# A graph block on eight cores: the 512 wide activations kept turned, the degrees of all pairs spread by TensorE, a new order of work, and two first loads issued by ScalarE

## The chip, the cores and the metric

The kernel runs on all 8 cores of one Trainium2 chip. Each core does 16 of the 128 graphs with all the weights, and no core talks to another. The time is the device time of the slowest core in microseconds (us). Where this text says PE, DVE, ACT, POOL and SP, it means the engines TensorE, VectorE, ScalarE, GpSimd and SyncE. "PEld" is TensorE's weight load.

## What is computed

For each graph there are 128 nodes with 256 features (x) and an adjacency matrix adj (128x128, non-negative, zero where there is no edge). Four blocks follow each other, each with a residual and a layer norm:

```
x = layernorm(x + gcn(x, adj))        # three times adj @ (x @ W) + b, relu after the first two
x = layernorm(x + hyper(x, adj))
x = layernorm(x + attention(x, adj))  # rows weighted by a softmax over the nodes
x = layernorm(x + diffusion(x, adj))  # three hops with exp(leaky(edge)) * adj, rows divided by their sums
```

The change is in the second block. With H = (adj != 0), w = adj's first row, D = 1/(H w) for each node and B = 1/(nodes of a hyperedge), it computes

```
K  = H B H^T                            # 128x128, symmetric
h  = relu(D * (K @ (x @ W1^T)) + b1)    # 128 x 512: the 512 wide activations
h  = layernorm(h) * gamma + beta
y  = D * (K @ (h @ W2^T)) + b2;  out = y + x
```

## The kernel before, in words

Every core takes its 16 graphs as 8 pairs (`G = 2`, pairs 0 to 7). A pair goes through some 28 steps on PE, and nearly each of them leaves its result in one of 8 PSUM banks, from which ACT and DVE make the operands of the next. Products are done in three matmuls: `mm3` multiplies hi by hi, hi by lo and lo by hi, where ACT copies the rounded part (`_hi`) and DVE subtracts it to get the rest (`_lo`). So L577, L578 and L579 (L591 to L593 in the changed kernel) are the lines of most matmuls, L1030 that of most `_lo` parts on DVE, and L810 that of all copies on ACT. Two helper steps, `nodes_mix` (L592) and the turns (`turn`, a matmul with `ident`), are plain float32 matmuls.

The order of the work is written out by hand: `PE_PLAN`, `ACT_PLAN`, `DVE_PLAN`, `POOL_PLAN` and `SP_PLAN` give each step of each pair a number, and `in_order` (L277) sorts an engine's steps by it. The numbers only set the order. What starts a step are the semaphores in `after` and the engine's turn. Pairs overlap: while pair 3 is in its second block, pair 6 is in its first. `take` (L554) hands PE the eight banks in turn, and waits until the step that used the bank eight takes ago has been read.

The steps of the second block, for pair p:

- `k` (L675) makes K and the sums H w in one bank, and ACT's `k` copies both to `kdeg`. DVE's `deg_floor`, `deg_rec` and `degree` make `deg_inv`, a column for each graph.
- `kx` (L684) gives (K x)^T, split into `kxT` hi and lo.
- `widen` (L690), for each of the two graphs g: `kxT` is the operand that is loaded into the array, `hyp_w1T` streams by, 512 wide. The result lies with nodes on the partitions, 128 x 512.
- `h_pre_` (L1093, DVE) multiplies by `deg_inv` and adds b1 as a row. `relu` (L890, ACT) follows in place, and `stats_h` (L1102, DVE) and `moments_lnh` take mean and variance of the rows.
- `turn_h` (L696, PE): four turns of 128x128 for each graph, since the next product needs h with features on the partitions. `hT_hi_` and `hT_lo_` split the turned h.
- `narrow` (L703): h @ W2^T, 12 matmuls of 256 columns for each graph. `s_` (L1112, DVE) scales by the row's 1/std, which POOL's `root` makes. `mix` multiplies by K, and `r1` (L1121, DVE) multiplies by `deg_inv` and adds.

At the start PE first runs `WARM_UP` = 9 matmuls of `ident` (L797) and then "fills" of three (L571), which nobody reads. Two of the six fills are at the very end. POOL does half of the `h1_lo` and `h2_lo` parts of the first block (pairs 4 to 7, L1310 and L1315). SP issues all loads and stores.

## Time and profile before

| | |
|---|---|
| median of 3 runs | 226.32 us (226.11 to 226.57) |
| the profiled execution | 225.47 us |
| its slowest core's span | 223.7 us (cores 222.6 to 223.7 us) |
| busy on that core | PE 215.3, PEld 204.9, DVE 161.5, ACT 145.2, POOL 124.0 us |
| granted clock of TensorE, mean | 0.994 to 1.000 |

The profiled execution takes 1.8 us more than the span from its first to its last instruction, and stands 0.85 us below the median. A page of the profile shows busy times, a chain of the work that ended last, groups of instructions by line and form, and DMA issues. The trace can be asked for a timeline, for waits, and for busy times by stretch.

### The profile page before, as it was taken

The page shows a single profiled execution, that of the slowest core. Times are in us where ns is not written, and L with a number is a line of the kernel's source. Part 1 is how long each engine was busy: PE and PEld are TensorE (multiplying, and loading weights), DVE is VectorE, ACT ScalarE, POOL GpSimd, SP SyncE. Part 2 cuts the span into 40 slices and gives each one's busy share as a digit, 9 for nine tenths or more (in the row PEclk, how much of TensorE's full clock was granted, in tenths as well). Part 3 has the DMA queues.
Part 4 walks back from the last instruction along what each step waited for, and adds up shares of the span by engine and source line. Part 5 has one row for each costly group of instructions (what it writes and reads, how often), then busy time and mean ns, then how long its engine had stood idle before and what let it go on. Part 6 is the DMA issues. An engine that isn't in the chain of part 4 may idle for free.

```text
span 223.7 us, 5137 instructions; the slowest of 8 cores (222.6 to 223.7 us)
## 1 busy us (share of the span) xinstructions
PE 215.3 (96%) x1592; PEld 204.9 (92%) x1592; DVE 161.5 (72%) x513; ACT 145.2 (65%) x339; POOL 124.0 (55%) x227
## 2 busy tenths in 40 slices
PE   7899999999999999999999999999999999999990
PEld 7897999999999999999999999999999999998980
DVE  0444548479565769759899877967879788996894
ACT  3347678677498458565758656755668588786740
POOL 2113576994985979874544793560375616254433
PEclk9999999999999999999999999999999999999998
DMA  4979448010000000000000000000000010011112
GB/s 109 234 208 293 95 121 254 14 47 0 3 0 0 4 0 0 4 0 0 0 4 1 3 0 0 4 1 0 3 0 23 29 47 0 4 48 48 50 47 94
DMA packets 9022, 10.03 MB, mean 45 GB/s; under 512 B 930, under 2 KB 7588, under 8 KB 8996
## 3 DMA queue, kind: packets, MB, share of 16 engines
q1 hardware_dynamic: 8996, 9.71, 15.4%
q8 instruction: 13, 0.21, 0.4%
q14 instruction: 13, 0.11, 0.2%
HBM read 7.61 MB, written 2.10 MB: 43 GB/s over the span
## 4 chain that ended last, share of the span: by engine, by line
PE 83%; issue 5%; DVE 4%; DMA 3%; POOL 2%; SPq 1%; ACT 0%; POOLq 0%; DVEq 0%
PE bank L577 19%; PE bank L578 18%; PE bank L579 18%; PE bank L592 9%; PE bank L700 3%; PE bank L715 3%; DMA x_in<-in_x 3%; PE bank L585 3%; PE bank L783 2%; PE bank L681 2%; PE bank L777 2%; PE bank L733 1%; DVE x L1164 1%; PE bank L615 1%; PE bank L741 1%
## 5 line engine op out<-in xcount | busy, mean ns | idle before, releaser
L1320 POOL TENSOR_SCALAR ln_var_eps<-ln_mean_var 128x2 f32<-128x2 f32 x31 | 7.1, 230 | 42.4 <-DVE ln_mean_var L1022 41.8
L838 ACT ACTIVATE x<-x,ln_shift,ln_rstd 128x256 f32<-128x256 f32 x48 | 26.3, 598 | 6.6 <-POOL ln_shift L1328 6.5
L1323 POOL TENSOR_TENSOR ln_rstd<-ln_var_eps,neg_half 128x2 f32<-128x2 f32 x31 | 22.3, 719 | 2.6
L577 PE MATMUL bank<-w_hop_hi,x3T_hi 128*128 128x256 f32 x64 | 19.0, 296 | 0.4 <-DVE x3T_lo L1030 0.4
L577 PE MATMUL bank<-w2c_hi,hT_hi 128*128 128x256 f32 x64 | 18.9, 296 | 0.0
L579 PE MATMUL bank<-w_hop_hi,x3T_lo 128*128 128x256 f32 x64 | 18.0, 281 | 0.0
L1016 DVE BATCH_NORM_STATS2 ln_stats<-x 128x6 f32<-128x256 f32 x48 | 17.8, 413 | 0.2
L578 PE MATMUL bank<-w_hop_lo,x3T_hi 128*128 128x256 f32 x64 | 17.9, 280 | 0.0
L579 PE MATMUL bank<-w2c_hi,hT_lo 128*128 128x256 f32 x64 | 17.9, 279 | 0.0
L578 PE MATMUL bank<-w2c_lo,hT_hi 128*128 128x256 f32 x64 | 17.9, 279 | 0.0
L1099 DVE SCALAR_TENSOR_TENSOR h_act<-bank,deg_inv,hyp_b_row 128x512 f32<-128x512 f32 x16 | 11.9, 742 | 7.6 <-issue 5.9
L577 PE MATMUL bank<-hyp_w1T_hi,kxT_hi 128*128 128x512 f32 x32 | 13.5, 422 | 0.0
L810 ACT ACTIVATE hT_hi<-bank 128x512 fp32r<-128x512 f32 x16 | 9.5, 592 | 5.6 <-PE bank L700 5.4
L577 PEld LDWEIGHTS bank<-w_hop_hi,x3T_hi 128*128 128x128 f32 x64 | 12.1, 189 | 0.9 <-issue 0.8
L579 PE MATMUL bank<-hyp_w1T_hi,kxT_lo 128*128 128x512 f32 x32 | 12.6, 395 | 0.0
L578 PE MATMUL bank<-hyp_w1T_lo,kxT_hi 128*128 128x512 f32 x32 | 12.6, 395 | 0.0
L1118 DVE SCALAR_TENSOR_TENSOR h_w<-bank,lnh_rstd,hyp_shift 128x256 f32<-128x256 f32 x16 | 7.5, 477 | 6.5 <-PE bank L579 6.2
L1344 POOL TENSOR_TENSOR alphaT<-e_exp,adjT 128x256 f32<-128x256 f32 x8 | 6.4, 799 | 10.5 <-ACT e_exp L947 10.5
L578 PEld LDWEIGHTS bank<-w_hop_lo,x3T_hi 128*128 128x128 f32 x64 | 12.1, 189 | 0.1
L577 PEld LDWEIGHTS bank<-w2c_hi,hT_hi 128*128 128x128 f32 x64 | 12.1, 189 | 0.1
L578 PEld LDWEIGHTS bank<-w2c_lo,hT_hi 128*128 128x128 f32 x64 | 12.1, 189 | 0.1
L579 PEld LDWEIGHTS bank<-w2c_hi,hT_lo 128*128 128x128 f32 x64 | 12.0, 188 | 0.0
(180 smaller groups left out, 830.1 us busy)
## 6 DMA issues: line engine op xcount, KB each, us to landing
x_in<-in_x SPq DMA_DIRECT2D x8, 256.0 KB, 4.3
out<-y SPq DMA_DIRECT2D x7, 256.0 KB, 2.2
adjT<-in_adjT SPq DMA_DIRECT2D x8, 128.0 KB, 7.0
x<-in_w SPq DMA_DIRECT2D x3, 256.0 KB, 6.9
qkv<-in_w_hop SPq DMA_DIRECT2D x2, 384.0 KB, 6.1
y_pair<-in_hyp_w2T SPq DMA_DIRECT2D x1, 512.0 KB, 9.8
h_act<-in_hyp_w1T SPq DMA_DIRECT2D x1, 512.0 KB, 9.4
bk_rows<-in_dif_bk SPq DMA_DIRECT2D x1, 384.0 KB, 4.2
```

The lines of the kernel that those rows point to most:

```text
L577: mm(dst, lhsT[0], rhs[0], start=start, stop=False)
L578: mm(dst, lhsT[0], rhs[1], start=False, stop=False)
L579: return mm(dst, lhsT[1], rhs[0], start=False, stop=stop)
L585: last = turn(dst[:, at:at + N], src[:, g, c * P:(c + 1) * P], ident[:])
L592: last = mm(dst[:, at:at + N], src[:, g, c * P:(c + 1) * P], mix[:, g, 0:N], start=True, stop=True)
L810: return nc.scalar.activation(dst, src, ACT.Copy)
L838: nc.scalar.activation(buf[p][:, g, :], buf[p][:, g, :], ACT.Identity, bias=shift[n][p][:, g:g + 1], scale=rstd[n][p][:, g:g + 1]).then_in ...
L1016: v.bn_stats(stats[n][p][:, g, :], src).then_inc(stated[n].sem, 1)
L1099: v.scalar_tensor_tensor(h_act[p][:, g, :], bank_of(f"widen{g}", p)[:, 0:DH], deg_inv[p][:, g:g + 1], hyp_b1_row[:], ALU.mult, ALU.add).th ...
L1118: v.scalar_tensor_tensor(h_w2[p][:, g, :], bank_of(f"narrow{g}", p)[:, 0:F], rstd["lnh"][p][:, g:g + 1], hyp_shift[:], ALU.mult, ALU.add). ...
L1320: gp.tensor_scalar(var_eps[n][p][:], mean_var[n][p][:, :, 1], EPS, None, ALU.add).then_inc(averaged[n].sem, 1)
L1323: gp.tensor_tensor(rstd[n][p][:], var_eps[n][p][:], neg_half[:], ALU.pow).then_inc(rooted[n].sem, 1)
```

## The change

In the second block:

1. `degree_row` (PE, L778 in the changed kernel): two turns of `deg_inv`, spread over 128 columns, put each node's D into a bank along the columns. `k_scale` (DVE, L1183) multiplies `kdeg` by it. So D is in K's columns both for `kx` and for `mix`; `r1` becomes a plain addition.
2. `widen` swaps its operands. Slices of `hyp_w1T` are loaded, `kxT` streams by, 256 wide (both graphs), 24 matmuls for a pair where there were 12 of 512. The result has features on the partitions already, so `turn_h` is gone (8 turns for a pair). b1 is a column now, and ACT's `relu` reads the bank itself with it as its bias, so `h_pre_` is gone.
3. With nodes no longer on the partitions, `stats_h` and `moments_lnh` are gone. Instead `w2c` gets two columns of ones, so that `narrow` is 258 wide and gives each node's sum; ACT squares h (`square`), DVE adds the four quarters (`add_squares`), PE turns the sum (`turn_q`, two turns), DVE reduces it (`mean_square`) and takes the mean (`mean_off_`), and POOL makes variance and root in four steps (`root_h`).

At the start: `ax`, `h1` and `s2` of pair 0 are split into two parts with signals of their own, ACT issues the loads of `w1` and `vec_cols`, and all six fills stand ahead of `h1` of pair 0. All `h1_lo` and `h2_lo` are on DVE. All five plans have new numbers.

```diff
             def kx(p):
-                after(pe, k_sb, p)
+                after(pe, k_scaled, p)
...
-            def widen(g, p):
-                bank = take(f"widen{g}", p)
+            def widen(half, p):
+                bank = take(f"widen{half}", p)
                 pe.wait_ge(*lo_made["hyp_w1T"])
                 after(pe, kx_lo, p)
-                rows_by(bank[:, 0:DH], kxT[p], hyp_w1T, g).then_inc(widen_ps.sem, 1)
-
-            def turn_h(g, p):
-                bank = take(f"turn_h{g}", p)
-                after(pe, relu_sb, p, g + 1)
-                for h in range(HC):
-                    last = turn(bank[:, h * N:(h + 1) * N], h_act[p][:, g, h * P:(h + 1) * P], ident[:])
-                last.then_inc(hT_ps.sem, 1)
+                for i in range(HC // 2):
+                    h = half * (HC // 2) + i
+                    for c in range(FC):
+                        last = mm3(bank[:, i * G * N:(i + 1) * G * N], part(hyp_w1T, ALL, c, slice(h * P, (h + 1) * P)),
+                                   part(kxT[p], ALL, c, ALL, ALL), start=(c == 0), stop=(c == FC - 1))
+                last.then_inc(widen_ps.sem, 1)
+
+            def turn_q(p):
+                bank = take("turn_q", p)
+                after(pe, squares_added, p)
+                for g in range(G):
+                    last = turn(bank[:, g * N:(g + 1) * N], h_act[p][:, 0, g * N:(g + 1) * N], ident[:])
+                last.then_inc(q_ps.sem, 1)
...
+            def degree_row(p):
+                bank = take("deg", p)
+                after(pe, deg_done, p)
+                for g in range(G):
+                    last = turn(bank[:, g * N:(g + 1) * N], deg_inv[p][:, g:g + 1].to_broadcast([P, P]), ident[:])
+                last.then_inc(deg_ps.sem, 1)
...
-            def relu(g, p):
-                after(act, h_pre, p, g + 1)
-                nc.scalar.activation(h_act[p][:, g, :], h_act[p][:, g, :], ACT.Relu).then_inc(relu_sb.sem, 1)
+            def relu(half, p):
+                act.wait_ge(*const_in["hyp_b1"])
+                after(act, widen_ps, p, half + 1)
+                after(act, q_ps, h_act.before(p))
+                for i in range(HC // 2):
+                    h = half * (HC // 2) + i
+                    last = nc.scalar.activation(h_act[p][:, h, :], bank_of(f"widen{half}", p)[:, i * G * N:(i + 1) * G * N],
+                                                ACT.Relu, bias=hyp_b1_col[:, h:h + 1])
+                last.then_inc(relu_sb.sem, 1)
...
+            def square(half, p):
+                after(act, hT_lo, p, half + 1)
+                rows = of_half(h_act[p], half)
+                nc.scalar.activation(rows, rows, ACT.Square).then_inc(squared.sem, 1)
...
+            def k_scale(p):
+                after(dve, deg_ps, p)
+                after(dve, k_sb, p)
+                scaled = kdeg[p][:, :, 0:N]
+                v.tensor_tensor(scaled, scaled, bank_of("deg", p)[:, 0:G * N].rearrange("p (g n) -> p g n", g=G),
+                                ALU.mult).then_inc(k_scaled.sem, 1)
...
+            def add_squares(p):
+                h2 = h_act[p]
+                after(dve, squared, p)
+                v.tensor_tensor(h2[:, 0:2, :], h2[:, 0:2, :], h2[:, 2:4, :], ALU.add).then_inc(squares_added.sem, 1)
+                after(dve, squares_added, p, 1)
+                v.tensor_tensor(h2[:, 0, :], h2[:, 0, :], h2[:, 1, :], ALU.add).then_inc(squares_added.sem, 1)
...
+    "setup_fill5": 4.53,
+    "setup_fill3": 5.76,
+    "setup_load_w1": 0.01,
+    "setup_load_vec_cols": 0.02,
```

What the new numbers do is shown at two places of PE, each as the engine's rows in order. The first is PE's start: `ident` is the warm-up and the fills, `adjT,x_in` is `ax`, `incT_w,incT` is `k`, and `axT,w` is the beginning of `h1` of pair 0. Before:

```order
L797 MATMUL bank<-ident 128x128 x9
L571 MATMUL bank<-ident 128x128 x3
L592 MATMUL bank<-adjT,x_in 128x128 x4
L571 MATMUL bank<-ident 128x128 x6
L592 MATMUL bank<-adjT,x_in 128x128 x4
L577 MATMUL bank<-axT_hi,w_hi 128x256
```

And in the changed kernel:

```order
L842 MATMUL bank<-ident 128x128 x9
L585 MATMUL bank<-ident 128x128 x15
L712 MATMUL bank<-incT_w,incT 128x129 x2
L654 MATMUL bank<-adjT,x_in 128x128 x4
L585 MATMUL bank<-ident 128x128 x3
L591 MATMUL bank<-axT_hi,w_hi 128x256
```

`h1` of pair 0 no longer stands behind `ax` of pair 1; behind the warm-up there are 18 matmuls of `ident` ahead of it where there were 9, and `k` of pair 0 has moved ahead of it too.

The second is PE's end: `hop1` (`s_y2`, `alphaT`), `hop2` (`hop1`, `alphaT`) and the product y0 or y1 (`w_hop01`, `x3T`) of the last pair; the names carry the buffer's number. Before, the last rows of y0 of pair 7, `hop2` and the fills:

```order
L579 MATMUL bank3<-w_hop01_hi,x3T1_lo 128x256
L577 MATMUL bank3<-w_hop01_hi,x3T1_hi 128x256
L578 MATMUL bank3<-w_hop01_lo,x3T1_hi 128x256
L579 MATMUL bank3<-w_hop01_hi,x3T1_lo 128x256
L783 MATMUL bank4<-hop11,alphaT1 128x256
L783 MATMUL bank5<-hop11,alphaT1 128x256
L571 MATMUL bank6<-ident 128x128 x3
L571 MATMUL bank7<-ident 128x128 x3
```

And in the changed kernel:

```order
L591 MATMUL bank5<-w_hop01_hi,x3T1_hi 128x256
L592 MATMUL bank5<-w_hop01_lo,x3T1_hi 128x256
L593 MATMUL bank5<-w_hop01_hi,x3T1_lo 128x256
L822 MATMUL bank6<-s_y21,alphaT1 128x257
L822 MATMUL bank7<-s_y21,alphaT1 128x257
L828 MATMUL bank0<-hop11,alphaT1 128x256
L828 MATMUL bank1<-hop11,alphaT1 128x256
```

Both y0 and y1 of pair 7 now stand ahead of its `hop1`, `hop2` comes directly behind `hop1`, and no fill follows.

## Rows read from the trace of the kernel before

**Rows 1.** The page: span, and part 1, busy time of each engine.

```profile
span 223.7 us, 5137 instructions; the slowest of 8 cores (222.6 to 223.7 us)
PE 215.3 (96%) x1592; PEld 204.9 (92%) x1592; DVE 161.5 (72%) x513; ACT 145.2 (65%) x339; POOL 124.0 (55%) x227
```

**Rows 2.** Busy time by stretch: us, then PE, PEld, DVE, ACT, POOL, clock, DMA.

```profile
40.00:60.00 20.00, 20.00 (x151) 18.91 (x150) 12.51 (x29) 14.73 (x29) 15.96 (x18) 1.00 0.06 16
...
180.00:200.00 20.00, 20.00 (x149) 19.14 (x149) 17.95 (x62) 16.05 (x48) 7.78 (x19) 1.00 0.08 28
```

**Rows 3.** Chain of waits: start, us on the chain, what; turns at L700 and L760.

```profile
46.80 0.44 PE bank L700 x4
...
206.70 0.23 PE bank L760 x2
```

**Rows 4.** PE's timeline, 71 to 73 us: start us, us, engine, line, operation.

```profile
71.57 0.28 PE L578 MATMUL bank<-w2c_lo,hT_hi 128*128 128x256 f32 x1
71.69 0.28 PE L579 MATMUL bank<-w2c_hi,hT_lo 128*128 128x256 f32 x1
...
72.03 0.40 PE L578 MATMUL bank<-hyp_w1T_lo,kxT_hi 128*128 128x512 f32 x1
72.27 0.39 PE L579 MATMUL bank<-hyp_w1T_hi,kxT_lo 128*128 128x512 f32 x1
```

**Rows 5.** PE's timeline, 0 to 16 us.

```profile
1.52 4.21 PE L797 MATMUL bank<-ident 128*128 128x128 f32 x18 [1.52 <-POOL ident L1255]
5.52 1.41 PE L571 MATMUL bank<-ident 128*128 128x128 f32 x6
6.76 1.06 PE L592 MATMUL bank<-adjT,x_in 128*128 128x128 f32 x8
7.66 1.50 PE L571 MATMUL bank<-ident 128*128 128x128 f32 x12
9.95 1.13 PE L592 MATMUL bank<-adjT,x_in 128*128 128x128 f32 x8 [0.79 <-DMA x_in<-in_x]
10.84 0.36 PE L577 MATMUL bank<-axT_hi,w_hi 128*128 128x256 f32 x1
...
15.74 0.28 PE L577 MATMUL bank<-w_hi,h1T_hi 128*128 128x256 f32 x1
```

**Rows 6.** Timeline of all engines, 6 to 11 us: what waited for early loads.

```profile
6.20 0.19 POOL L1298 COPY incT_w<-adjT 128x2 f32<-128x2 f32 x1 [2.39 <-DMA adjT<-in_adjT]
...
10.57 0.63 ACT L810 ACTIVATE w_hi<-x 128x512 fp32r<-128x512 f32 x1 [1.56 <-DMA x<-in_w]
```

**Rows 7.** Groups by line and form: busy us, mean ns, idle before, releaser.

```profile
L1099 DVE SCALAR_TENSOR_TENSOR h_act<-bank,deg_inv,hyp_b_row 128x512 f32<-128x512 f32 x16 | 11.9, 742 | 7.6 <-issue 5.9 <-PE bank L579 1.6
L1016 DVE BATCH_NORM_STATS2 lnh_stats<-h_act 128x6 f32<-128x512 f32 x16 | 10.8, 678 | 1.1 <-ACT h_act L892 1.1
L892 ACT ACTIVATE h_act<-h_act 128x512 f32<-128x512 f32 x16 | 10.1, 631 | 2.4 <-DVE h_act L1099 2.3
L850 ACT ACTIVATE h1T_raw<-bank,vec_cols 128x256 f32<-128x256 f32 x16 | 6.7, 472 | 2.3 <-PE bank L579 2.3
L1310 POOL TENSOR_TENSOR h1T_lo<-h1T_raw,h1T_hi 128x512 fp32r<-128x512 f32 x4 | 5.2, 1291 | 1.1 <-ACT h1T_hi L810 1.1
L1145 DVE TENSOR_REDUCE neg_max<-bank 128x2 f32<-128x256 f32 x8 | 3.3, 411 | 0.7 <-PE bank L741 0.7
L1030 DVE TENSOR_TENSOR h1T_lo<-h1T_raw,h1T_hi 128x512 fp32r<-128x512 f32 x4 | 2.7, 684 | 0.1
```

**Rows 8.** Timeline of all engines, 213 to 217 us: the last pair's hops.

```profile
213.04 0.73 PEld L777 LDWEIGHTS bank<-s_y,alphaT 128*128 128x128 f32 x4 [0.28 <-POOL alphaT L1344]
...
214.68 0.20 DVE L1178 TENSOR_SCALAR sum_eps<-bank 128x1 f32<-128x1 f32 x2
...
215.91 1.13 PE L783 MATMUL bank<-hop,alphaT 128*128 128x256 f32 x4 [0.32 <-DVE hop L1190]
216.17 0.68 DVE L1197 TENSOR_TENSOR y<-bank,bk_sum 128x512 f32<-128x512 f32 x1
```

More of the change, by code:

```diff
@@ L223, in at @@
     def at(self, pair, k=None):
-        return pair * self.per + (self.per if k is None else k)
+        return (pair - self.first) * self.per + (self.per if k is None else k)
 class DmaSignal:
     def __init__(self, sems, dmas):
-        self.sems, self.per = sems, 16 * dmas
+        self.sems, self.per, self.first = sems, 16 * dmas, 0
     def of(self, pair):
@@ L254, in after @@
 def after(eng, signal, pair, k=None):
-    if pair >= 0:
+    if pair >= signal.first:
         eng.wait_ge(signal.of(pair), signal.at(pair, k))
@@ L475, in graph_block_kernel @@
         setup_read = {"setup_w2_sums": (w2_rows_sb, 1), "setup_wa": (wa_sb, 2)}
-        takes = [use for use in in_order(PE_PLAN) for _ in range(2 if use[0] in ("hop1", "hop2") else 1)]
+        takes = [use for use in in_order(PE_PLAN) for _ in range(2 if use[0] in ("hop1", "hop2") or use in (("ax", 0), ("h1", 0)) else 1)]
         bank_turn = {}
@@ L650, in s2_ @@
                 pe.wait_ge(*lo_made["w2"])
-                after(pe, h1_lo, p)
-                weigh(bank, h1T[p], w2).then_inc(s2_ps.sem, 1)
+                first = p == 0
+                after(pe, h1_lo, p, 1 if first else 2)
+                for at in range(G * FC):
+                    g, c = at // FC, at % FC
+                    if first and at == 1:
+                        after(pe, h1_lo, p, 2)
+                    last = mm3(bank[:, g * F:(g + 1) * F], part(h1T[p], ALL, c, g, ALL), part(w2, ALL, c, ALL),
+                               start=(c == 0), stop=(c == FC - 1))
+                last.then_inc(s2_ps.sem, 1)
             def as2(p):
@@ L705, in narrow @@
                 pe.wait_ge(*lo_made["w2c"])
-                after(pe, hT_lo, p, g + 1)
+                after(pe, hT_lo, p)
                 for h in range(HC):
-                    last = mm3(bank[:, 0:F], part(hT[p], ALL, g, h, ALL), part(w2c, ALL, h, ALL),
+                    last = mm3(bank[:, 0:F + 2], part(hT[p], ALL, h, g, ALL), part(w2c, ALL, h, ALL),
                                start=(h == 0), stop=(h == HC - 1))
@@ L841, in ax_hi_ @@
             def ax_hi_(p):
+                after(act, h1_ps, axT.before(p))
+                if p == 0:
+                    for c in range(FC):
+                        after(act, ax_ps, p, c + 1)
+                        copy(axT[p][0][:, c, :, :].rearrange("p g n -> p (g n)"),
+                             bank_of("ax", p, c)[:, 0:G * N]).then_inc(ax_hi.sem, 1)
+                    return
                 after(act, ax_ps, p)
-                after(act, h1_ps, axT.before(p))
-                copy(flat(axT[p][0]), bank_of("ax", p)[:]).then_inc(ax_hi.sem, 1)
+                copy(flat(axT[p][0]), bank_of("ax", p)[:]).then_inc(ax_hi.sem, 2)
             def rectified(p, bank, raw_, hi, col, ps, sb_, hi_sig, used, hi_used):
@@ L1050, in h1_lo_ @@
             def h1_lo_(p):
+                after(dve, s2_ps, h1T.before(p))
+                for c in range(FC) if p == 0 else ():
+                    after(dve, h1_hi, p, c + 1)
+                    v.tensor_tensor(h1T[p][1][:, c, :, :], h1T_raw[p][:, c, :, :], h1T[p][0][:, c, :, :].bitcast(F32),
+                                    ALU.subtract).then_inc(h1_lo.sem, 1)
+                if p == 0:
+                    return
                 after(dve, h1_hi, p)
-                after(dve, s2_ps, h1T.before(p))
                 trailing(flat(h1T[p][1]), flat(h1T_raw[p]), flat(h1T[p][0]), h1_lo)
@@ L1112, in s_, with mean_off_ @@
+            def mean_off_(g, p):
+                after(dve, narrow_ps, p, g + 1)
+                after(dve, averaged["lnh"], row_mean.before(p), 1)
+                v.tensor_scalar(row_mean[p][:, g:g + 1], bank_of(f"narrow{g}", p)[:, F:F + 1], 1.0 / DH, None,
+                                ALU.mult).then_inc(row_mean_made.sem, 1)
             def s_(g, p):
```

468 lines of the change are left out of this document (267 added, 201 removed), and 149 rows, old and new, of tables (ACT_PLAN, DVE_PLAN, PE_PLAN, POOL_PLAN).

## The prediction, made before the changed kernel was run

> **What bounds the kernel now.** I first read the page's busy times [rows 1]: PE is busy for 215.3 of 223.7 us, DVE for 161.5, ACT for 145.2, POOL for 124.0. A mean can hide stages with other limits, so the second view is the busy time by stretch [rows 2]: from 40 to 60 us and from 180 to 200 us PE is busy for 20.00 of 20.00 us, and the stretches between them read the same. "Busy" can still flatter PE, since its records overlap. The third view is therefore PE's timeline, where the distance between two starts is what an instruction really costs: 0.12 us for 256 columns, 0.24 us for 512 [rows 4]. The reader is to see that a matmul record of 0.28 us costs only 0.12. Over the whole trace these distances add up without gaps between the first real work and the last pair's hops. So what changes the time is PE's own work, its start before `h1` of pair 0, and its end. An engine beside it costs nothing until it makes PE wait.
>
> **The change, part by part.** The sum is made against the profiled execution, 225.47 us with a span of 223.7 us. The median of the runs is 0.85 us above it, and I carry that along.
>
> *Turns.* A group of four turns stands on the chain with 0.44 us, the two turns of a spread column with 0.23 us [rows 3]. The change removes 2 x 8 groups of four, 16 x 0.44 = 7.0 us. It adds `deg` and `turn_q`, two turns each, for 8 pairs: 16 x 0.23 = 3.7 us. Net **-3.3 us**.
>
> *Widen.* 12 x 0.24 = 2.9 us for a pair before, 24 x 0.12 = 2.9 us after [rows 4]: **0**, and at most +0.01 us for each two-digit start that I misread, which over 96 pairs of matmuls averages out to some tenths. The 96 added weight loads are free here, since `narrow` already loads weights for every 256 columns and still goes at 0.12 us. The Trainium skill, page "TensorE: Matmul & The Clock Gate", section "The mechanism", says otherwise: a weight load overlaps a running matmul only where they use different row groups, and the section "LDWEIGHTS (loading the stationary operand)" gives columns / 1.2 in ns, 107 ns for 128 columns. By these the sum would get 96 x 0.107 = 10.3 us more; the trace does not agree, as 0.12 us has no room for both.
>
> *Narrow.* Two columns on 256 in 192 matmuls: 192 x 0.12 x 2/256 = **+0.2 us**.
>
> *Start.* Before, the fill up to 6.76 us still runs at 1.2 GHz (6 records in 1.24 us), the later ones at 2.4 GHz (12 records from 7.66 us, 1.50 us with the last one's tail, so 0.66 us for a fill) [rows 5]. In the change five fills follow the warm-up: 5.52 + 1.24 + 4 x 0.66 = 9.4 us. Then `k` (as four turns, 0.45 us) and `ax` (8 records, 0.9 us) of pair 0 end at 10.7, fill 0 at 11.4, `h1` of pair 0 (12 x 0.12) at 12.8, `k` and `ax` of pair 1 and `ax` of pair 2 at 15.0. There `s2` of pair 0 begins, before at 15.74 [rows 5]. But by then PE has done a `k` (0.45 us) more and an `h1` (1.41 us) less, so of the 0.74 us it owes 0.96: **+0.2 us**. The loads must keep up. `w1` (256 KB) now stands ahead of `x_in` of pair 0. Before, 512 KB had landed when POOL read `adjT` of pair 1 at 6.20 us, and some 1.3 MB when ACT read `w2` at 10.57 us [rows 6]. With 640 KB ahead of and including it, `x_in` of pair 0 lands near 7.2 us, and PE wants it at 9.8. The fills cover this with over 2 us; without them a late load would cost its whole lateness.
>
> *End.* Before, `hop1` of pair 7 is followed by `y0`, which covers most of the way over DVE: from the first `sum_eps` at 214.68 to `hop2` at 215.91 are 1.23 us, and PE waits 0.32 us there and 0.28 us for `alphaT` [rows 8]. In the change nothing stands between `hop1` and `hop2`, so the wait is the whole chain, about 1.25 us, while `alphaT` is covered by two products: **+0.7 us**. The `y` addition at 216.17 (0.68 us on DVE), behind which `hop2`'s reader stood, has moved ahead: **-0.3 us**. The two fills that stood behind `hop2` ran beside DVE's last work: 0.
>
> *The other engines.* ACT: `relu` from a bank is 4 x 0.472 instead of 2 x 0.631, the copies of h have the price of SBUF sources, and two squares are added at `relu`'s 0.631 [rows 7]: (1.89 - 1.26) + 0.1 + 1.26 = 2.0 us for a pair, 16 us in all, so 161 of 221. DVE loses 16 x (0.742 + 0.678) us and the small moments, 2 us; it gets 8 halves of `_lo` work from POOL at 0.684, additions of 512 and 256 columns (0.684 and about 0.41 us by the reduction over 256), the scaling and the reduction at 0.41, and three small ones [rows 7]: -24.7 and about +25, so 161 as before. POOL loses 8 x 1.29 and gains two small steps for each pair. None comes near PE in the mean. But ACT is at 14.73 of 20 us in the stretch from 40 to 60 [rows 2], and one or two pairs' 2.0 us make that 17 to 19. DVE has 17.95 in the stretch from 180 to 200. A queue so full is often late for somebody, and PE takes its banks strictly in turn. The trace has no row for these waits. The lower bound is 0 (PE now never waits in the middle, with DVE at 90%), the upper about 3 us: in three such stretches PE would wait 1 us each. I take **+0.5 us**, nearer to the lower end, because the rows show a nearly full DVE beside a PE without a gap.
>
> Sum: -3.3 + 0 + 0.2 + 0.2 + 0.7 - 0.3 + 0.5 = -2.0 us. Some tenths of the small waits scattered before may go too; I take -2.1: span 221.6, profiled execution 223.4, median **224.2 us**, 0.9% faster.
>
> **Rivals.**
>
> *A, PE stays full and the new order hides the rest.* Then the 0.5 us are 0 and DVE's last chain is met by less queueing: -2.6 to -3.2 us, 223.1 to 223.7. For it: PE has no gap between 16 and 180 us now. Against it: 16 us more on ACT.
>
> *B, the gain is eaten in the dense stretches.* `relu` now reads PE's bank itself, so a late ACT holds the bank. If the waits come to 2 to 3 us, the time is 225.7 to 226.7, no change to be told.
>
> *C, slower, by ACT.* `relu`, copy, square for both halves must be done before `turn_q` frees `h_act` (one buffer) for the next pair's `relu`. The serial way is 0.94 + 0.63 + 0.68 + 0.63 + 0.68 + 0.41 us and a turn, about 4.2 us even when nobody stands ahead. If ACT's queue is behind by more than the work PE has between two pairs' `widen`, PE stops. It decides from 0.4 us for each of the 8 pairs: 3.2 us, less the 0.5 us already taken, give 226.9. At 0.5 us for each pair it is 227.7. Against it: two pairs' blocks are over 10 us of PE apart.
>
> *D, the loads.* `w1` and `x_in` share the way into the core and pair 0 starts late. PE begins to wait where `x_in` lands 2.6 us later than the 7.2 I expect, and each further us is one us: landing at 12.5 us gives 226.9. The Trainium skill, page "DMA: Bandwidth & Descriptors", section "Issuing engines are not separate DMA queues", says that transfers from different engines run on the same 16 DMA engines and only save issue time. By that rule nothing is gained but the issue, and `x_in` moves back; with the fills ahead it costs nothing here.
>
> *E, the weight loads show* (the rule above): 96 loads at most of their own 0.19 us busy time would be up to 18 us, at 107 ns 234.5. The trace speaks against it.
>
> *F, the change does not do what it says:* PE's records must fall by 64 turns and rise by 32 and by 96. The order of the instructions shows that they do, and a single table load on ACT, so the squares bring none. No chance of its own.
>
> **How the numbers follow.** A measurement of this kernel can tell about 0.2% from no change, 0.45 us. Chances: forecast (223.8 to 225.8) 0.62, A 0.20, B 0.08, C 0.07, D 0.02, E 0.01. Faster by over 0.2% is the forecast and A and a little of B: 0.83. Within 0.2%: 0.07. Slower: C, D, E: 0.10. The range leaves out the best tenth of A and what is above B's middle: 222.9 to 226.2.
>
> **What would show it.** PE busy near 212 us, still 20 of 20 in the stretches between 20 and 180 us. Distances in `widen` of 0.12 us with 256 columns. `s2` of pair 0 starting at 15.0 us, give or take 0.3. A wait of about 1.2 us in front of the last `hop2`. ACT busy for about 161 us, DVE for about 161, POOL for about 117. The forecast is wrong if PE shows waits on `relu` or on `hT_lo` that add up to over 1.5 us, or if the first `ax` waits for its load.

## The result, and the profile after

The changed kernel takes 224.52 us (median of 4 runs, 224.44 to 224.62), the kernel before beside it 226.44 us (4 runs, 226.11 to 226.68). The ratio is 0.9924, with a 95% interval of 0.9901 to 0.9947: 0.8% faster. In a later set on another chip it took 224.46 us, at a ratio of 0.994. In one run of 252.58 us and one of 228.59 us further below, the cores of one die or of both show a lower granted clock than in the other runs of the same kernel, and the ratios leave these two out.

The page of the changed kernel, span and part 1, and two lines of the view of the cores (span, mean granted clock):

```profile
span 222.6 us, 5344 instructions; the slowest of 8 cores (221.3 to 222.6 us)
PE 213.2 (96%) x1656; PEld 207.4 (93%) x1656; DVE 170.0 (76%) x531; ACT 157.8 (71%) x374; POOL 127.6 (57%) x236
```

```profile
core 4: 221.3 us, clock 0.988
...
core 6: 222.6 us, clock 0.992
```

The profiled execution takes 224.44 us. The shorter core has the lower mean clock: the view's granted clock is 1.00 until PE has done its last work and falls to 0.50 only behind it (on core 4 it is 0.55 from 216 to 218 us). So the mean says something of the end of the program and nothing of its start.

Against [rows 1] PE fell by 2.1 us with 64 instructions more. DVE rose by 8.5 us, ACT by 12.6, POOL by 3.6. The page names core 1 the slowest, and core 6 is as long. The next two views are of core 1: all of PE's waits (total, times, longest), and busy time by stretch (us, then PE, PEld, DVE, ACT, POOL, clock, DMA).

```profile
PE bank L842 <- POOL neg_half L1366: 1.5, 1, 1.5
PE bank L828 <- DVE hop L1299: 1.0, 1, 1.0
PE bank L753 <- DVE h_w L1227: 0.4, 1, 0.4
```

```profile
40.00:60.00 20.00, 20.00 (x175) 20.00 (x174) 15.46 (x43) 17.77 (x39) 17.73 (x21) 1.00 0.09 23
60.00:80.00 20.00, 19.61 (x164) 19.33 (x163) 16.22 (x34) 13.41 (x28) 17.36 (x24) 1.00 0.00 1
...
180.00:200.00 20.00, 20.00 (x152) 19.25 (x150) 18.53 (x67) 16.30 (x50) 8.45 (x22) 1.00 0.09 29
```

Between start and end PE waits once, 0.4 us at 70.70 us, on every core. The kernel before had a wait of the same size elsewhere, which the prediction passed over. PE's waits there (core 3, two of four lines):

```profile
PE bank L577 <- DVE x3T_lo L1030: 0.4, 1, 0.4
PE bank L783 <- DVE hop L1190: 0.3, 1, 0.3
```

The first stands at 202.31 us, on every core, and is gone in the changed kernel. In all other stretches from 20 to 200 us PE of the changed kernel is busy for 20.00 of 20 us, as in [rows 2], though ACT went from 14.73 to 17.77 us in the stretch from 40 to 60. The start of core 1, on PE's timeline, which answers to [rows 5]:

```profile
5.52 4.44 PE L585 MATMUL bank<-ident 128*128 128x128 f32 x30
9.80 0.61 PE L712 MATMUL bank<-incT_w,incT 128*128 128x129 f32 x4
...
11.14 0.83 PE L585 MATMUL bank<-ident 128*128 128x128 f32 x6
11.88 0.37 PE L591 MATMUL bank<-axT_hi,w_hi 128*128 128x256 f32 x1
...
15.54 0.36 PE L591 MATMUL bank<-w_hi,h1T_hi 128*128 128x256 f32 x1
```

The five fills take 4.44 us here. On cores 0, 2, 4 and 5 they take 3.51 us. The column of the granted clock reads 1.00 all through this start, but the distances from record to record show two levels: about 0.21 us at first and 0.11 us later, so 1.2 and 2.4 GHz. On the four quick cores the step comes within the warm-up, on core 1 about halfway through the fills. `s2` of pair 0 so starts between 14.15 and 15.54 us, by core. From there to `hop2` of pair 7 it is 199.43 to 199.53 us on every core, and before it was 200.16 to 200.33. The end of core 1, all engines, which answers to [rows 8]:

```profile
214.02 0.16 DVE L1287 TENSOR_SCALAR sum_eps<-bank 128x1 f32<-128x1 f32 x1 [0.28 <-PE bank L822]
...
214.43 0.88 DVE L1299 SCALAR_TENSOR_TENSOR hop<-bank,sum_inv,y_pair 128x256 f32<-128x256 f32 x2
...
214.97 1.13 PE L828 MATMUL bank<-hop,alphaT 128*128 128x256 f32 x4 [0.99 <-DVE hop L1299]
```

PE waits 0.99 us for the bare chain over DVE, where before it waited 0.32 us. (The 0.28 us for `alphaT` in [rows 8] is idle time of the weight load, PEld. The view of PE's waits before does not list it.) From `hop2` to the end of the span are 7.63 us, before 7.79.

Groups by line and form (busy us, mean ns, idle before), those whose price moved and two that kept theirs:

```profile
L960 ACT ACTIVATE h_act<-bank,hyp_b_col 128x256 f32<-128x256 f32 x32 | 13.4, 470 | 9.3 <-PE bank L593 5.8 <-issue 1.8 <-PE bank L738 1.5
L1109 DVE TENSOR_TENSOR hT_lo<-h_act,hT_hi 128x512 fp32r<-128x512 f32 x16 | 13.2, 828 | 2.8 <-ACT hT_hi L855 2.8
...
L1109 DVE TENSOR_TENSOR h2T_lo<-h2T_raw,h2T_hi 128x512 fp32r<-128x512 f32 x8 | 8.2, 1021 | 1.9 <-ACT h2T_hi L855 1.8
L1130 DVE TENSOR_TENSOR x<-bank,x 128x512 f32<-128x512 f32 x8 | 5.4, 680 | 0.0
```

ACT's `relu` from a bank is at its price of 470 ns for each instruction, and so is the square with 627 ns. DVE's subtractions of two tiles in SBUF take 828 and 1021 ns in the mean, where [rows 7] has 684. The addition that reads a bank stays at 680.

### The profile page after: what moved, and what is told of

Same layout as the page of the kernel before. It is cut to its first block, busy times and chain, and to the rows that moved or that the text cites. A ratio compares the mean times of both kernels' runs of the same rounds, so it can differ in the third digit from the quotient of the medians.

```text
span 222.6 us, 5344 instructions; the slowest of 8 cores (221.3 to 222.6 us)
## 1 busy us (share of the span) xinstructions
PE 213.2 (96%) x1656; PEld 207.4 (93%) x1656; DVE 170.0 (76%) x531; ACT 157.8 (71%) x374; POOL 127.6 (57%) x236
## 4 chain that ended last, share of the span: by engine, by line
PE 92%; POOL 3%; issue 2%; DVE 1%; ACT 0%; POOLq 0%
PE bank L591 20%; PE bank L593 20%; PE bank L592 20%; PE bank L606 6%; PE bank L753 3%; PE bank L654 3%; PE bank L599 3%; PE bank L822 3%; PE bank L828 3%; PE bank L585 2%; PE bank L842 2%; PE bank L712 2%; PE bank L771 1%; PE bank L629 1%; PE bank L805 1%
## 5 line engine op out<-in xcount | busy, mean ns | idle before, releaser
L960 ACT ACTIVATE h_act<-bank,hyp_b_col 128x256 f32<-128x256 f32 x32 | 13.4, 470 | 9.3 <-PE bank L593 5.8
L591 PE MATMUL bank<-w2c_hi,hT_hi 128*128 128x258 f32 x64 | 19.1, 298 | 0.0
L591 PE MATMUL bank<-kxT_hi,hyp_w1T_hi 128*128 128x256 f32 x64 | 18.6, 290 | 0.0
L592 PE MATMUL bank<-w2c_lo,hT_hi 128*128 128x258 f32 x64 | 18.1, 283 | 0.0
L593 PE MATMUL bank<-w2c_hi,hT_lo 128*128 128x258 f32 x64 | 18.1, 283 | 0.0
L592 PE MATMUL bank<-kxT_lo,hyp_w1T_hi 128*128 128x256 f32 x64 | 17.9, 279 | 0.0
L593 PE MATMUL bank<-kxT_hi,hyp_w1T_lo 128*128 128x256 f32 x64 | 17.9, 279 | 0.0
L1462 POOL TENSOR_TENSOR alphaT<-e_exp,adjT 128x256 f32<-128x256 f32 x8 | 6.0, 749 | 20.0 <-ACT e_exp L1026 20.0
L1109 DVE TENSOR_TENSOR hT_lo<-h_act,hT_hi 128x512 fp32r<-128x512 f32 x16 | 13.2, 828 | 2.8 <-ACT hT_hi L855 2.8
L1407 POOL TENSOR_TENSOR adjT_parts_lo<-adjT,adjT_parts_hi 128x256 fp32r<-128x256 f32 x8 | 7.8, 981 | 8.2 <-ACT adjT_parts_hi L855 8.2
L1402 POOL TENSOR_TENSOR x<-x_in,b_b_rows 128x512 f32<-128x512 f32 x8 | 11.5, 1454 | 1.0 <-PE bank L606 0.7
```

Of the source, the lines that this page charges most:

```text
L591: mm(dst, lhsT[0], rhs[0], start=start, stop=False)
L592: mm(dst, lhsT[0], rhs[1], start=False, stop=False)
L593: return mm(dst, lhsT[1], rhs[0], start=False, stop=stop)
L960: last = nc.scalar.activation(h_act[p][:, h, :], bank_of(f"widen{half}", p)[:, i * G * N:(i + 1) * G * N], ACT.Relu, bias=hyp_b1_col[:, h: ...
L1109: v.tensor_tensor(dst, src, hi.bitcast(F32), ALU.subtract).then_inc(done.sem, 1 if done.per == 1 or done is hT_lo else 2)
L1402: gp.tensor_tensor(x1[p][:], x_in[p][:], both(b3_row), ALU.add).then_inc(x_b3_made.sem, 1)
```

## The experiments

The theory after the result: (1) the forecast's terms for PE's work hold, (2) the five fills at the start cost time that nothing needs, (3) the new waits are small, and they come from DVE beside POOL and not from ACT. Rivals: the removed turns are not worth their distances; ACT's added work is what PE waits for; the start is bound by the loads. Runs of one set share a chip: the first four (the kernel before there 225.6 us), the next four (225.83), the last four (226.03). The kernel before moves by 0.4 us between these sets, so a difference of two medians from different sets is uncertain by as much; each ratio is against the kernel before of its own set.

### The changed kernel again

> The changed kernel once more, as the base for the other runs of this set. Both theories: 224.4 to 224.7 us. Theory 1 (PE's clock sets the start: the 30 records of the five fills cost 3.4 to 4.3 us according to when the clock rises, and the slowest of eight cores is nearly always one on which it rises late) expects s2 of pair 0 to start anywhere from 14.1 to 15.6 us on the eight cores, and from there to the last hop2 the same 199.4 to 199.5 us on all. Rival (the first loads set the start): the cores' starts would follow the waits on loads, and PE would show such waits.

224.46 us (224.27 to 224.55, 6 runs), ratio 0.994 (0.9923 to 0.9957). In the profiled execution `s2` of pair 0 starts at 14.54 to 15.47 us, from there to `hop2` it is 199.47 to 199.57 us, and no core's PE waits for a load. The rival is out.

### Fewer fills ahead

```diff
-    "setup_fill4": 7.00,
-    "setup_fill1": 7.64,
-    "setup_fill2": 8.29,
+    "setup_fill4": 212.50,
+    "setup_fill1": 212.60,
+    "setup_fill2": 212.70,
```

> Three of the five fills ahead of k of pair 0 moved behind the last hop2. Theory 1 (the fills themselves hold PE up): three fills of 0.66 us less, so on cores with a late clock s2 of pair 0 starts up to 2.0 us earlier; k of pair 0 can start at about 7.8 us, when POOL has made its operand, so on cores with an early clock the gain is only 0.6 us. The time falls by 1.0 to 1.9 us, to 222.6 to 223.5 us. Rival (the fills are needed, because without them the clock rises later, or the loads are not there): PE waits on loads or goes on at 1.2 GHz into ax and h1, and the time stays within 0.5 us of the changed kernel or gets worse.

222.86 us (222.80 to 223.41, 5 runs), ratio 0.9875 (0.9857 to 0.9894): 1.6 us less. `k` of pair 0 starts at 7.01 to 8.19 us and `s2` at 12.83 to 13.99, so the work comes up by 1.6 us and the time falls by as much. On all cores `ax` and `h1` go at the distances of 2.4 GHz (0.12 us for 256 columns), so the step up has come by then without the three fills. What they had covered is small: at `k` PE now waits 0.18 to 0.45 us for POOL's `incT_w` on four cores. The fills were mostly no cover but a cost.

### y0 of the last pair between the hops

In PE's order and in DVE's:

```diff
-    "y0": (126.93, 148.64, 158.76, 179.53, 185.86, 194.09, 199.61, 205.68),
+    "y0": (126.93, 148.64, 158.76, 179.53, 185.86, 194.09, 199.61, 209.30),
...
-    "y0": (130.23, 151.00, 163.19, 182.09, 189.82, 195.98, 201.22, 208.25),
+    "y0": (130.23, 151.00, 163.19, 182.09, 189.82, 195.98, 201.22, 210.60),
```

> The product y0 of pair 7 moved back between its hop1 and hop2, on PE and on DVE, as it stood before the change. Theory (the bare chain hop1, DVE, hop2 costs about 1 us of PE's idle time at the end): the wait of 0.99 us goes to 0.3 to 0.4 us, but hop1 now waits 0.6 us for alphaT, which is ready at 212.2 us on the slowest core; net 0.3 to 0.6 us less, 223.9 to 224.3 us. Rival (the end is set by the last DVE and POOL chain, which now gets the y0 addition back on it): no change or 0.3 us more.

224.28 us (224.00 to 224.35, and one run of 252.58), ratio 0.993 (0.9913 to 0.9947). The wait ahead of `hop2` is gone, but `hop1` comes earlier and waits 0.55 us for POOL's `alphaT` (L1462). From `s2` of pair 0 to `hop2` it is 199.06 to 199.30 us, some 0.3 us less. The medians differ by 0.2 us, which is about what can be told: the gain is shown by the trace, and barely by the time.

### The turns of deg twice

```diff
+                for again in range(2):
                     for g in range(G):
                         last = turn(bank[:, g * N:(g + 1) * N], deg_inv[p][:, g:g + 1].to_broadcast([P, P]), ident[:])
```

> Each of the two turns in deg is issued twice, 16 turns more in all, with the same result. Theory (PE is the bound and each of its instructions lies on the path at its full distance): 16 x 0.11 = 1.8 us more, 226.2 to 226.4 us. Rival (PE is only busy by the page and waits for others, hidden by overlapping records): 0 to 0.7 us more.

225.65 us (225.47 to 225.93, 12 runs), ratio 0.9992 (0.9977 to 1.0008). Against the changed kernel beside it this is +1.2 us, under the 1.8 that I expected and above the rival's 0.7. The 16 added turns stand at distances of 0.11 us, 1.8 us in all, and the 0.4 us wait at `mix` is gone: what PE does ahead of a wait shortens it. From `s2` of pair 0 to `hop2` 1.3 us are added, near 1.8 - 0.4. So a turn costs its distance, less any wait that it fills. With 16 turns too many the kernel is no faster than the one before.

### Without the squares

```diff
-                after(act, hT_lo, p, half + 1)
-                rows = of_half(h_act[p], half)
-                nc.scalar.activation(rows, rows, ACT.Square).then_inc(squared.sem, 1)
...
-                after(dve, squared, p)
+                after(dve, hT_lo, p)
```

> Left out: ScalarE's square of h (its additions then add up h itself). It removes 16 squares of 0.63 us, 10 us of ACT, and keeps every other instruction and PE's order. Theory: ACT's new 16 us lie beside PE's work and cost nothing, so that the time stays within 0.3 us of the changed kernel (224.2 to 224.7 us), and ACT is busy for 148 us instead of 158. Rival (my term of +0.5 us for fuller queues was real, and ACT is the fuller one): the time falls by 0.5 us or more, to 223.9 or less, and PE's 0.4 us wait at mix of pair 1 goes.

224.37 us (224.20 to 224.74, 6 runs), ratio 0.9929 (0.9903 to 0.9956): no change to be told. ACT is busy for 149.4 us, DVE for 171.1. The wait at `mix` (of pair 0, which the expectation calls pair 1) is 0.4 us as before. The squares, the largest part of ACT's added work, cost nothing, and they do not cause that wait.

### The low halves of pairs 4 to 7 back on POOL

Out of DVE's order, into POOL's, and the same for `h2_lo`:

```diff
-    "h1_lo": (13.30, 19.71, 23.02, 29.70, 43.23, 50.30, 64.92, 78.48),
+    "h1_lo": (13.30, 19.71, 23.02, 29.70, None, None, None, None),
+    "h1_lo": (None, None, None, None, 43.23, 50.30, 64.92, 78.48),
```

> One part of the change undone: the low halves of h1 and h2 of pairs 4 to 7 are made by POOL again, at the same places in the order. It takes 8 instructions from DVE and gives POOL 8 of about 1.3 us. Theory (the place of this work is not on PE's path; DVE has room): the time stays within 0.3 us of the changed kernel, 224.2 to 224.8 us, DVE falls by 7 us to 163, POOL rises by 10 to 138. First rival (DVE's crowding costs PE time): faster by over 0.4 us. Second rival (POOL is late for s2 and s3, since each of its instructions takes 0.6 us longer and its queue is in order): slower by 0.5 to 3 us, with PE waiting for h1T_lo or h2T_lo from POOL.

228.28 us (228.19 to 228.53, 6 runs), ratio 1.0101 (1.0072 to 1.0130): 3.8 us more than the changed kernel, and slower than before. The second rival holds, and its bound of 3 us was too low. DVE falls to 166.2 us, POOL rises to 136.0. PE's waits on core 3, and two rows of POOL's timeline:

```profile
PE bank L755 <- DVE h_w L1229: 1.7, 1, 1.7
...
PE bank L593 <- POOL h1T_lo L1428: 1.3, 1, 1.3
...
PE bank L593 <- POOL h2T_lo L1433: 0.7, 1, 0.7
```

```profile
53.25 1.30 POOL L1468 TENSOR_TENSOR x<-x 128x512 f32<-128x512 f32 x1
54.50 1.29 POOL L1428 TENSOR_TENSOR h1T_lo<-h1T_raw,h1T_hi 128x512 fp32r<-128x512 f32 x1
```

POOL works 18.59 of the 20 us from 40 to 60 in this kernel and 19.25 of the next 20. `h1T_lo` stands behind `xx` (L1466, L1468) there, with no gap. POOL's totals of 55 to 60% say nothing of this stretch. The wait at `h_w` grew from 0.4 to 1.7 us and two new ones came: 1.3 + 0.7 + 1.3 = 3.3 of the 3.8 us. The numbers of the order were left as they were; another order might hide some of it.

### DVE beside POOL, by itself

Nine phases run one after the other. In each, DVE, POOL and ACT repeat one operation, each on tiles of its own (DVE's kind, then how often on DVE, POOL and ACT):

```
PHASES = (("two_sbuf", 8, 0, 0), ("two_sbuf", 16, 14, 0), ("psum_one", 16, 14, 0), ("one_sbuf", 16, 14, 0),
          ("two_half", 16, 10, 0), ("none", 0, 6, 0), ("two_sbuf", 12, 0, 16), ...) 
```

> A measurement by itself, with the kernel's work left out (only a copy of x reaches the output): DVE's subtraction of two 512 wide tiles in SBUF alone, then beside POOL's subtractions of 512 wide tiles, then the same with one source in PSUM, then a one-source scaling from SBUF, then a 256 wide addition, all beside POOL; POOL alone; DVE beside ACT's copies; POOL beside ACT; ACT alone. Theory (in the changed kernel DVE is slower where it reads two SBUF tiles while POOL works): 0.68 us alone, 1.0 to 1.4 us beside POOL, 0.68 with a PSUM source beside POOL, and POOL 1.29 alone and longer beside DVE. Beside ACT 0.68, and ACT's copy 0.63 in both. Rival (the spread of 0.68 to 1.35 us in the kernel comes from something else, such as the store and load traffic or semaphores): 0.68 in all phases.

The rows of a tile (ns min/median/max, first and last start). DVE's subtraction from SBUF alone, beside POOL, beside ACT; then with a bank as source, the scaling and the 256 wide addition, these three beside POOL:

```profile
L83 DVE TENSOR_TENSOR dve_out<-src,other x8: 691/692/693, 9.8 to 14.9; 128x512 f32<-128x512 f32 x8
...
L83 DVE TENSOR_TENSOR dve_out<-src,other x16: 693/1632/1634, 15.9 to 39.9; 128x512 f32<-128x512 f32 x16
...
L83 DVE TENSOR_TENSOR dve_out<-src,other x12: 691/692/693, 106.6 to 114.6; 128x512 f32<-128x512 f32 x12
...
L85 DVE TENSOR_TENSOR dve_out<-bank,other x16: 690/691/692, 40.9 to 51.8; 128x512 f32<-128x512 f32 x16
...
L87 DVE TENSOR_SCALAR dve_out<-src x16: 427/1366/1505, 60.1 to 80.3; 128x512 f32<-128x512 f32 x16
...
L89 DVE TENSOR_TENSOR dve_out<-src,other x16: 424/1366/1450, 81.1 to 97.4; 128x256 f32<-128x256 f32 x16
```

And POOL's, beside DVE's subtraction from SBUF, beside the one with a bank, and alone:

```profile
L102 POOL TENSOR_TENSOR pool_out<-pool_src,pool_other x14: 1588/1588/1789, 15.9 to 37.8; 128x512 f32<-128x512 f32 x14
...
L102 POOL TENSOR_TENSOR pool_out<-pool_src,pool_other x14: 1262/1264/1269, 41.0 to 58.4; 128x512 f32<-128x512 f32 x14
...
L102 POOL TENSOR_TENSOR pool_out<-pool_src,pool_other x6: 1261/1262/1262, 98.2 to 104.9; 128x512 f32<-128x512 f32 x6
```

Two SBUF tiles: 0.69 us alone, 1.63 beside POOL, more than the 1.0 to 1.4 that I expected. With a bank as source: 0.69 beside POOL too. A 256 wide addition at 424 ns becomes 1366. The scaling from a single tile in SBUF suffers as well, which I had not forecast; its fastest row is 427 ns. POOL goes from 1262 to 1588 ns, ACT's copy stays at 0.63 us. The rival (0.68 in all phases) is out.

### Three edits together

The edits of "fewer fills" and "y0 between the hops", and on DVE:

```diff
-    "incidence": (5.58, 8.41, ...),
-    "edge_inv": (5.98, 8.81, ...),
+    "incidence": (4.90, 8.41, ...),
+    "edge_inv": (4.92, 8.81, ...),
```

> The changed kernel with three edits: three of the five new fills behind the last hop2, y0 of pair 7 between hop1 and hop2, and DVE makes the incidence of pair 0 and its inverse ahead of w1's low half. Theory: the two gains add up, as one lies at the start and one at the end: 1.6 us and 0.2 us below the changed kernel, 222.6 to 222.8 us, and s2 of pair 0 starts up to 0.3 us earlier than with fewer fills alone (12.8 to 14.0 us), if the wait of 0.5 us for POOL's incidence weights goes: 222.4 to 222.6. Rival (w1's low half comes later and h1 waits for it instead): no gain from the third edit, 222.7 to 222.9.

222.60 us (222.46 to 223.28, 5 runs), ratio 0.9853 (0.9823 to 0.9883). The gains add up, as far as sets on two chips can be compared: from `s2` of pair 0 to `hop2` it is 199.12 to 199.20 us, as with y0 between the hops. `s2` of pair 0 starts at 12.46 to 13.83 us, against 12.83 to 13.99 with fewer fills alone.

### Two more moves in PE's order

```diff
-    "ax": (9.38, ...),
+    "ax": (8.93, ...),
-    "mix0": (67.83, ...),
-    "mix1": (69.13, ...),
+    "mix0": (69.60, ...),
+    "mix1": (69.62, ...),
```

> The kernel with fewer fills, y0 of pair 7 between the last hops and the incidence of pair 0 first, with two more edits in PE's order: mix of pair 0 moves behind h1 of pair 7, where PE waits 0.4 us for DVE now, and ax of pair 0 goes ahead of k of pair 0. Theory: the 0.4 us wait goes (PE has 1.9 us of other work there) and the way from s2 of pair 0 to hop2 of pair 7 falls from 199.1 to 198.7 us; ax no longer waits for POOL's incidence weights, so that s2 of pair 0 starts 0.2 to 0.5 us earlier. Together 0.4 to 0.9 us below 222.6: 221.7 to 222.2 us. Rival (r1 and what hangs on it comes 1.4 us later and PE waits there instead; x_in lands after adjT and ax waits for it): 222.6 or more.

224.17 us (223.83 to 225.83, 10 runs), ratio 0.9906 (0.9873 to 0.9938): 1.6 us more than the three edits, and from `s2` of pair 0 to `hop2` 201.0 to 201.1 us instead of 199.1 to 199.2. One half came as expected: `s2` of pair 0 starts at 12.19 to 13.14 us, 0.3 to 0.7 earlier. The other turned round. PE's waits on core 0:

```profile
PE bank L591 <- ACT h1T_raw L906: 1.7, 1, 1.7
...
PE bank L654 <- DMA x_in<-in_x: 0.4, 1, 0.4
PE bank L606 <- DVE h_w L1227: 0.3, 1, 0.3
```

The 1.7 us stand at `s2` of pair 6, which my rival did not name. PE takes its eight banks strictly in turn. Counted in the order, eight takes ahead of `s2` of pair 6 was `kx` of pair 2 before the move. Once both mixes stand behind `h1` of pair 7, it is that `h1`, and ACT reads it only behind `relu` of another pair, from 77.43 us on. A step moved past another changes which old result a later step waits for. Even the wait for `h_w` did not go: it is 0.3 instead of 0.4 us and stands at the next step, `kx` of pair 2. On three cores `ax` of pair 0 waits 0.2 to 0.4 us for `x_in`, as the rival said.

### One fill only

```diff
-    "setup_fill3": 5.76,
-    "setup_fill0": 10.24,
+    "setup_fill3": 212.80,
+    "setup_fill0": 212.90,
```

on top of the three edits.

> The same kernel as the one with three fills moved, the last hops filled and the incidence of pair 0 first, with the two other fills ahead of h1 of pair 0 moved behind the end as well, so that only the one behind the warm-up stays. Theory (the remaining fills only pass the time until incT_w and until ax_lo are ready; where PE was at 2.4 GHz it stays there): s2 of pair 0 starts at the same time as with them, the time is 222.4 to 222.8 us. Rival (the fills are what brings the clock up in time): the granted clock rises later than 12 us, the fp32 products of h1 and k run at 0.24 us for 256 columns, and the time is 0.5 to 3 us higher.

222.05 us (221.77 to 222.53, 5 runs), ratio 0.9812 (0.9772 to 0.9852). This is the lowest median, 1.9% under the kernel before. The three edits with two fills more were measured on another chip, and the intervals of the two ratios overlap; that the last two fills cost anything is not shown, only that they are not needed. PE's start on core 3:

```profile
5.52 0.84 PE L585 MATMUL bank<-ident 128*128 128x128 f32 x6
6.59 0.68 PE L712 MATMUL bank<-incT_w,incT 128*128 128x129 f32 x4 [0.24 <-POOL incT_w L1414]
...
8.75 0.36 PE L591 MATMUL bank<-axT_hi,w_hi 128*128 128x256 f32 x1 [0.58 <-DVE axT_lo L1116]
8.95 0.28 PE L592 MATMUL bank<-axT_lo,w_hi 128*128 128x256 f32 x1
9.06 0.28 PE L593 MATMUL bank<-axT_hi,w_lo 128*128 128x256 f32 x1
```

Waits of 0.24 and 0.58 us stand where the fills stood (0.93 and 0.58 on core 2), and behind the first step the products still go at 0.12 us on every core: the clock stays at 2.4 GHz. `s2` starts at 12.40 to 13.14 us; the latest core is 0.7 us earlier than with the two fills.

### The first loads by SP, on top of the three edits

Out of ACT's order, into SP's:

```diff
-    "setup_load_w1": 0.01,
-    "setup_load_vec_cols": 0.02,
...
+    "setup_vec_cols": 2.30,
+    "setup_w1": 2.40,
```

> The same kernel (three fills moved, last hops filled, incidence of pair 0 first) with one part of the change undone: w1 and the vectors are loaded by SP's queue, behind adjT and x_in of pair 0 and adjT of pair 1, and not by ACT's. Theory (where no fill covers the start, the place of a load is worth its time): adjT of pair 0 lands up to 0.5 us earlier and k and ax start earlier, but w1 lands about 1 us later, and its two halves (0.63 and 0.67 us) come just in time or up to 0.7 us late for h1 at 8.9 to 10.2 us: the time is between 0.3 us less and 0.7 us more than with ACT's queue, 222.3 to 223.3 us. Rival (both queues' transfers share the same way in, so the order alone counts and nothing else moves): the same time within 0.1 us.

225.01 us (223.78 to 228.59, 12 runs), ratio 0.9941 (0.9914 to 0.9968): 2.4 us more, over three times my bound of 0.7. PE's timeline on core 2, and its busy time by stretch:

```profile
10.96 0.36 PE L591 MATMUL bank<-axT_hi,w_hi 128*128 128x256 f32 x1 [2.13 <-DVE axT_lo L1116]
...
12.05 0.41 PE L593 MATMUL bank<-axT_hi,w_lo 128*128 128x256 f32 x1
12.26 0.41 PE L591 MATMUL bank<-axT_hi,w_hi 128*128 128x256 f32 x1
```

```profile
11.00:16.50 5.50, 5.50 (x34) 5.50 (x35) 1.67 (x5) 2.48 (x6) 0.79 (x2) 0.69 0.96 292
```

`k` starts early (6.4 to 7.7 us), but ACT has `w1` only at 8.53 us on this core, some 4 us later than with its own queue where I had expected 1, and its queue and DVE's hold what makes `axT` behind `w1`. PE stands for 2.13 us. Then its granted clock falls to 0.69 in the mean from 11 to 16.5 us, its products go at distances of 0.21 us, and from `h1` to `s2` are 5.25 instead of 3.65 us. On core 0, with a wait of 1.79 us, the clock stays and it is 3.65. The late load so costs twice: the wait, and on cores 2, 4, 5 and 7 another 1.6 us of clock.

### The first loads by SP in the changed kernel

The same edit without the three others.

> The changed kernel with one part undone: w1 and the vectors are loaded by SP's queue, behind adjT and x_in of pair 0 and adjT of pair 1, and not by ACT's. Theory (the five fills cover the loads, as I forecast): the time is the changed kernel's within 0.2 us, 224.3 to 224.7 us, and s2 of pair 0 starts at 14.1 to 15.5 us as before, set by the fills alone. Rival (w1 lands late for h1): s2 of pair 0 starts later by 0.3 us or more, and the time is 224.8 or more.

227.84 us (227.57 to 229.69, 12 runs), ratio 1.0078 (1.0052 to 1.0103): 3.4 us more than the changed kernel. My theory falls. The rival's time comes out, but not its reason, as it is not `h1` that waits. On core 2 of both kernels, the arrival of `w1` on ACT's timeline. With SP's queue:

```profile
8.58 0.63 ACT L855 ACTIVATE w_hi<-x 128x512 fp32r<-128x512 f32 x1 [6.57 <-DMA x<-in_w]
```

With ACT's queue:

```profile
4.93 0.63 ACT L855 ACTIVATE w_hi<-x 128x512 fp32r<-128x512 f32 x1 [1.92 <-DMA x<-in_w]
```

And PE with SP's queue:

```profile
5.52 3.83 PE L585 MATMUL bank<-ident 128*128 128x128 f32 x30
11.58 0.68 PE L712 MATMUL bank<-incT_w,incT 128*128 128x129 f32 x4 [2.23 <-POOL incT_w L1414]
```

`k` needs nothing of `w1`. But DVE makes `w1`'s low half (9.24 us) ahead of `incidence` of pair 0 in its queue, POOL's `incT_w` waits for that, and `k` for POOL. Five fills cover 3.8 us and not 6.1. With DVE's order turned, `k` was no longer late (above).

The wait is not all. The latest `k` starts 1.8 us later than the latest one of the changed kernel (11.58 against 9.80 us), `s2` of pair 0 3.3 us later (18.79 against 15.54). Busy time by stretch on core 2 shows the rest, in the clock column:

```profile
12.00:14.00 2.00, 2.00 (x16) 2.00 (x15) 0.79 (x2) 1.16 (x3) 0.13 (x2) 0.75 1.07 339
14.00:16.00 2.00, 2.00 (x12) 2.00 (x11) 0.76 (x2) 0.40 (x2) 0.00 (x0) 0.50 0.84 269
```

The granted clock fell here too, and from `k` to `s2` are 7.2 us instead of 5.7. The same happened on cores 1 and 6, and these three are the longest.

## Why the prediction was right, and where it was off

The median came out 0.3 us above the forecast 224.2, inside its own range, and that is in part luck. The profiled execution missed by more: 224.44 against 223.4. The forecast carried the 0.85 us between profile and median along, and after the change that is 0.08. The profile of before showed a quick execution of its kernel, that of after a usual one: in all ten runs of the changed kernel the slowest core has a span of 222.5 to 222.8 us, and in the two that were profiled it is a core on which the fills run long at the lower clock. So two errors met: 1.0 us too low for the profiled execution, 0.8 too high for the distance to the median.

One reading of the kernel before was wrong: the distances do not add up without gaps. PE waits 0.41 us at 202.31 us for `x3T_lo` (the line is shown above). The terms:

- **Turns, -3.3 us.** Holds, by two errors that cancel. The distances of the 64 turns removed sum to 6.05 us and not 7.0, those of the 32 added to 2.68 and not 3.7: -3.4 us. The chain's 0.44 and 0.23 us [rows 3] hold the step to the neighbour too.
- **Widen, 0.** Holds: the distances of `widen` sum to 23.31 us for all pairs, before 23.26. The Trainium skill's rule ("TensorE: Matmul & The Clock Gate", "The mechanism", "LDWEIGHTS (loading the stationary operand)") would by an estimate from its 107 ns have made 10.3 us of it. The trace does not agree: 0.12 us from start to start with a new weight for each product.
- **Narrow, +0.2.** Measured +0.6: 23.49 to 24.08 us with the steps to its neighbours.
- **Start, +0.2: the step that failed.** "In the change five fills follow the warm-up: 5.52 + 1.24 + 4 x 0.66 = 9.4 us" took the clock's rise from one core of one execution [rows 5]. On the core that sets the time, the fills end 0.4 us later and `s2` starts at 15.54 instead of 15.0. With the 0.96 us that PE owes, the term is 15.54 - 15.74 + 0.96 = +0.8. The larger miss is what I did not ask: three of the fills cost 1.6 us and could go, and in the end five of the six. "The fills cover this with over 2 us" treated as free what was on the path.
- **The loads (rival D).** I gave them no price with the fills ahead. True as the kernel stands, but undoing them costs 3.4 us, about 1.5 of it by the clock that falls behind the wait. The Trainium skill, page "DMA: Bandwidth & Descriptors", section "Issuing engines are not separate DMA queues", says that another issuing engine saves only the issue time. For this load the runs show more: ACT's queue also moved `w1` ahead of 512 KB, and brought it 3.0 to 4.1 us earlier, by core. The run changes the queue and the place in line together, so it does not tell the two apart.
- **End, +0.7 and -0.3.** Measured +0.7 (0.99 against 0.32 us) and -0.2. The size is right by two errors: the wait is 0.99 and not 1.25 us, and of the 0.60 us that I set against it 0.28 were PEld's. I took the chain from the first `sum_eps` to `hop2` for the wait. It is 1.38 us long after (213.59 to 214.97), but its first 0.39 us lie beside the second half of `hop1`.
- **Other engines, +0.5.** Measured 0: one wait of 0.39 us came, and the one of 0.41 us for `x3T_lo` went. The new wait has nearly the size that I gave it, but not my suspect. Without the squares it stays the same, and no wait on `relu` shows, which takes rival C's first condition away.
- **Totals.** ACT 157.8 for 161; DVE 170.0 for 161; POOL 127.6 for 117. Of DVE's missing 9 us, 7 lie in four groups with two tiles in SBUF: `hT_lo` (828 ns), `h2T_lo` (1021), and the additions of 512 and 256 columns of squares (792 and 586) stand above their prices of 0.684 and 0.42 us. On POOL the same instructions got longer: `x` from 1295 to 1454 ns, `adjT_parts_lo` from 740 to 981. I priced the moved work at 0.684 us from rows that stood beside an idle POOL. That all 11 us of POOL come of DVE is argued, not shown. The Trainium skill, page "SBUF — State Buffer", section "Who interferes with whom", says that a VectorE instruction with two inputs in SBUF contends with a GpSimd instruction that reads SBUF, that one holds the shared ports and the other blocks. The runs agree: 0.69 us alone and with a bank, 1.63 us beside POOL.

The terms as measured sum to -3.4 + 0 + 0.6 + 0.8 + 0.7 - 0.2 + 0 = -1.5 us, the spans differ by -1.1. The 0.4 us left lie in the steps between PE's other groups and are not assigned. No run makes the change of the second block without the new order of work or the other way round, so what the order is worth by itself stays open.

The 0.4 us at `mix` of pair 0 were followed in the trace of core 1, all engines:

```profile
64.81 1.63 DVE L1109 TENSOR_TENSOR h2T_lo<-h2T_raw,h2T_hi 128x512 fp32r<-128x512 f32 x1
...
65.97 1.62 POOL L1456 TENSOR_TENSOR x<-x 128x512 f32<-128x512 f32 x1
...
67.10 0.52 DVE L1212 TENSOR_SCALAR q_mean<-q_mean 128x2 f32<-128x2 f32 x1
...
67.70 0.57 POOL L1439 TENSOR_TENSOR mean_sq<-row_mean 128x2 f32<-128x2 f32 x1
```

DVE's `h2T_lo` takes 0.94 us over its price beside POOL's `xx`; behind it stand `row_mean` and `q_mean`, and only with them can POOL make 1/std for `h_w`. But POOL is itself in `xx` until 67.59 us, when `q_mean` ends at 67.62, and that `xx` takes 1.62 us where 1.29 is its price. So had both gone at their price, POOL would have begun `mean_sq` by 0.33 us earlier and not by 0.94: what makes the wait is both queues, each slowed beside the other, and POOL's order with `xx` ahead of `mean_sq`. This is argued from the rows. No run took the wait away by itself.
